# Expert walk with eight buffers for gathered rows and eight for results in place of four each

### Which function is being tuned?

```python
logits = jnp.einsum('btd,de->bte', X, Wg) + bg
topv, topi = jax.lax.top_k(logits, S)          # S = 2 of E = 8 experts
w = jax.nn.softmax(topv, axis=-1)
xs = X[:, :, None, :] * w[..., None]
out = X
for e in range(E):
    h = jax.nn.silu(jnp.einsum('btsd,dh->btsh', xs, W1[e])) * jnp.einsum('btsd,dh->btsh', xs, W3[e])
    y = jnp.einsum('btsh,hd->btsd', h, W2[e])  # D = 128, H = 512
    mask = (topi == e)[..., None]
    out = out + jnp.where(mask, y, 0.0).sum(axis=2)
...
x = x + 0.5 * _L1_ffn_ref(_layernorm(x, axis=-1), ...)
```

### What was edited?

Both rings grow from four to eight buffers, with a semaphore for each. `XG` grows in its place, and what is cut behind it (`XTt`, `SA`, `G32`, `GH`) moves up by 512 words. `YS` moves from the end of the arena to word 13344, where the attention keeps the low parts of its probabilities. The index tables at the end of the arena begin 512 words later. The order of the instructions in each stream stays.

```diff
         GRING = 3
-        XRING = 4
-        YRING = 4
+        XRING = 8
+        YRING = 8
...
-        assert used[0] <= ARENA - 1024
-        used[0] = ARENA - 1024
-        YS = carve([YRING, D], F32)
+        assert used[0] <= ARENA - 512
+        used[0] = ARENA - 512
         tile_ei = carve([64], I32)
...
         GL = carve([GRING, HB, P], F16)
+        used[0] = 13344
+        YS = carve([YRING, D], F32)
...
-        s_xg_in = [sem("xg_in0"), sem("xg_in1"), sem("xg_in2"), sem("xg_in3")]
+        s_xg_in = [sem("xg_in0"), sem("xg_in1"), sem("xg_in2"), sem("xg_in3"), sem("xg_in4"), sem("xg_in5"),
+                   sem("xg_in6"), sem("xg_in7")]
...
-        s_y_out = [sem("y_out0"), sem("y_out1"), sem("y_out2"), sem("y_out3")]
+        s_y_out = [sem("y_out0"), sem("y_out1"), sem("y_out2"), sem("y_out3"), sem("y_out4"), sem("y_out5"),
+                   sem("y_out6"), sem("y_out7")]
```

### Where does the old version spend its time?

One profiled execution on the slowest core, in us unless ns is written; L12 is line 12 of the kernel. 1 busy time (PEld: TensorE's weight loads), 2 busy tenths in 40 slices (PEclk: granted clock), 3 DMA queues, 4 the chain that ended last, 5 costly groups with the idle time before them and its releaser, 6 DMA issues.

```text
span 1028.9 us, 33896 instructions
## 1 busy us (share of the span) xinstructions
PE 905.3 (88%) x13160; PEld 644.9 (63%) x13160; DVE 799.8 (78%) x2394; ACT 680.0 (66%) x1187; POOL 738.0 (72%) x690
## 2 busy tenths in 40 slices
PE   5789999999999778889887999999999966888884
PEld 3467767767766555666554677777777754555663
DVE  6889988888899876856646898988888887844563
ACT  6688888888776456455555777877777744544453
POOL 5789899899877555566555988878878754555652
PEclk9999999999999889999988999999999988998997
DMA  5201001100120011112120000000000001121222
GB/s 149 83 2 43 13 33 44 32 15 2 38 70 3 2 30 49 38 42 83 37 63 7 2 3 2 13 3 2 13 3 9 7 2 35 37 42 38 83 63 80
DMA packets 21118, 33.79 MB, mean 33 GB/s; under 512 B 4578, under 2 KB 10466, under 8 KB 20964
## 3 DMA queue, kind: packets, MB, share of 16 engines
q1 hardware_dynamic: 14544, 19.29, 6.0%
q0 software_dynamic: 5888, 12.07, 4.5%
q10 hardware_dynamic: 532, 0.27, 0.1%
HBM read 22.44 MB, written 9.18 MB: 31 GB/s over the span
## 4 chain that ended last, share of the span: by engine, by line
PE 57%; DVE 23%; issue 7%; ACT 6%; POOL 3%; another core or an unknown queue 2%; DMA 1%; SPq 0%; DVEq 0%; POOLq 0%; ACTq 0%
PE ps L1771 8%; PE ps L1582 7%; PE ps L1584 6%; PE ps L1583 6%; DVE arena L1244 4%; PE ps L1801 4%; PE ps L1737 3%; PE ps L1802 3%; PE ps L1803 3%; PE ps L2006 3%; DVE arena L1552 2%; PE ps L1811 2%; PE ps L2020 2%; PE ps L1748 2%
## 5 line engine op out<-in xcount | busy, mean ns | idle before, releaser
L735 POOL TENSOR_TENSOR arena<-arena 128x1024 f16<-128x1024 f32 x190 | 345.0, 1816 | 97.5 <-ACT arena L928 86.7
L920 ACT ACTIVATE arena<-ps,lift 128x1024 f32<-128x1024 f32 (+1 forms) x192 | 186.9, 973 | 88.2 <-PE ps L1781 83.9
L1244 DVE CUSTOM_DVE_ANT_0 arena<-ps,mask_qk 128x512 bf16<-128x512 f32 (+3 forms) x512 | 224.5, 485 | 23.7 <-PE ps L1737 22.6
L782 POOL DMA_INDIRECT arena<-x_rows,arena x92 | 90.6, 985 | 105.7 <-PE ps L1981 65.1
L1771 PE MATMUL ps<-arena 64*128 64x512 f16 (+3 forms) x1536 | 149.2, 300 | 9.4 <-ACT arena L920 6.1
L1801 PE MATMUL ps<-arena 128*128 128x65 f16 x1280 | 131.5, 196 | 0.8 <-DVE arena L1268 0.7
L1802 PE MATMUL ps<-arena 128*128 128x64 f16 x1280 | 130.9, 194 | 0.0
L1803 PE MATMUL ps<-arena 128*128 128x65 f16 x1280 | 130.6, 194 | 0.0
L1801 PEld LDWEIGHTS ps<-arena 128*128 128x128 f16 x1280 | 117.6, 98 | 9.4 <-DVE arena L1268 1.2
L790 POOL DMA_INDIRECT y_rows<-arena x92 | 91.4, 993 | 44.6 <-issue 23.2
L1802 PEld LDWEIGHTS ps<-arena 128*128 128x128 f16 x1280 | 118.1, 99 | 0.3 <-issue 0.3
(11 more groups left out here) (269 smaller groups left out, 2726.6 us busy)
## 6 DMA issues: line engine op xcount, KB each, us to landing
stage<-in_L_ffn_W SPq DMA_DIRECT2D x4, 1024.0 KB, 5.4
arena<-y_rows SPq DMA_DIRECT2D x16, 256.0 KB, 3.2
x_rows<-XN SPq DMA_DIRECT2D x8, 256.0 KB, 2.2
arena<-x_rows,arena POOLq DMA_INDIRECT x92
y_rows<-arena POOLq DMA_INDIRECT x92
stage<-in_L_attn_Wkv SPq DMA_DIRECT2D x2, 512.0 KB, 6.6
out_x<-X SPq DMA_DIRECT2D x4, 256.0 KB
X<-in_L_attn_tokens SPq DMA_DIRECT2D x3, 256.0 KB, 5.1
```

The source lines that it names most:

```text
L735: g.tensor_tensor(PL[:, b, :, cols], P32[:, :, cols], PH[:, b, :, cols], ALU.subtract).then_inc(s_pl, 1)
L782: g.indirect_dma_start(XG[:, t % XRING, :], None, x_rows[t // HT], bass.IndirectOffsetOnAxis(ap=row_i[:, 0, t:t + 1], axis=0)).then_inc(s_ ...
L920: a_.activation(P32[:, :, UNIT_AT[u]:UNIT_AT[u] + UNIT_W[u]], ps[:, 4:6, 0:UNIT_W[u]], ACT.Exp, bias=lift[:]).then_inc(s_ex_p, 1)
L1244: v_.tensor_tensor_reduce(masked[:, x, 0:w], ps[:, 2 + x, at:at + w], mask_qk[:, CH - w:CH], 1.0, NEG, ALU.add, ALU.max, accum_out=MX[:, i ...
```

### What were the times without the change?

| | us |
|---|---|
| median of three runs | 1027.16 |
| lowest and highest | 1025.53, 1029.67 |
| the profiled execution, its own time | 1030.67 |
| its span in the trace | 1028.9 |
| TensorE busy | 905.3 (88%) |
| VectorE busy | 799.8 (78%) |
| GpSimd busy | 738.0 (72%) |
| ScalarE busy | 680.0 (66%) |
| 92 gathers (line 782) on GpSimd | 90.6 |
| 92 scatters (line 790) on GpSimd | 91.4 |

### What did the forecast say?

TensorE was taken to set the pace in both expert walks. If a third of two small waits were for buffers, the gain would be 6.5 us; about 1 us was taken, giving 1026 us, range 1019 to 1032 us.

### What happened to the run time?

The kernel now needs 2.0% more time.

The median rose from 1028.70 us (10 runs of the kernel before) to 1049.84 us (9 runs); the ratio is 1.0204, with a 95% interval of 1.0185 to 1.0223. The profiled execution took 1048.63 us, with a span of 1046.7 us.

The account below looks back on a forecast made before the run.

Parts of the forecast that it names:

- the 36.9 us that GpSimd waited for a free row buffer: Second expert walk, 29 pieces: GpSimd's largest wait there, which the change takes away; said to look like a lot.
- a wait for the result at the scatter: GpSimd in the expert walks: said to replace its wait for a free buffer at the gather, with the same eight-tile lag.
- The 2.8 us a tile: Expert walks: TensorE's pace, from two turned tokens 5.60 us apart; GpSimd close behind at some 2.56 us a tile.
- No buffer was waited for: Expert walks: gathers have about 8.5 us to land, result buffers over 8 us, so neither consumer should wait for a buffer.
- The end of the walk: Last scatter, begun at 1016.85 and released by ScalarE's result: eight buffers were said not to move that.
- The way to a slower end: Early gathers issued in a bunch crowd transfers; three more stalls of up to 2.9 us give about 1035 us.
- the 0.13 given to slower: Whole kernel: chance of slower by over 0.5%, beside 0.67 for within 0.5% and 0.20 for faster.

### Why was the prediction wrong?

**The main cause.** The wait that the eight row buffers took off GpSimd was its pause between pairs of transfers. Without it GpSimd issues its indirect transfers in runs of four, 0.30 us apart, and while such a run lasts TensorE's semaphore updates reach the other engines late: 141 of 494 recorded updates over 1 us after the matmul's end, against 96 of 488 before. ScalarE and VectorE start late, and the tiles take longer. Put back alone, with all sixteen buffers in place, the old wait of the gather gave 1027.71 us, a ratio of 0.9998 to the kernel before; the old kernel, with nothing changed but its gathers let go in pairs so that runs of four arise, took 1049.01 us against the 1049.84 us of the change.

**The step that failed.** The prediction called the 36.9 us that GpSimd waited for a free row buffer the wait of the engine that runs ahead, and so worth nothing. For the buffers that was right; that the wait also spaced GpSimd's transfers, and that their spacing acts on TensorE, was not seen. The prediction even said what would replace it, a wait for the result at the scatter, and that came about (52.1 us in the second walk). It took the one wait to be as harmless as the other. They differ in what they leave between the transfers: the old wait mostly allowed a gather and a scatter in a row (54 runs of two), the new one mostly two of each (29 runs of four).

**A sign in the rows that was read past.** In the kernel before, the turned token at 963.68 ended by its row at 963.96, GpSimd was free at 964.48, and yet the gather, said to wait for that token, began only at 965.39. The semaphore records put TensorE's update at 965.13, 1.17 us late. The lateness was there before the change; the change made it longer. A wait that outlives the end of its releaser by a microsecond was taken for a plain wait. The 2.8 us a tile of those rows was taken for TensorE's own pace, too. With the scatters left out of GpSimd, and so nearly all late updates gone, the median from one turned token to the next in the second walk was 2.52 us, against 2.89 us before and 3.15 us with the change.

**No buffer was waited for: right.** The prediction estimated some 8.5 us for a gather to land before its tile is turned. From the end of the issue to the turn the second walk had a median of 10.2 us before, and a gather landed a median 2.2 us after its issue, so four buffers were enough; with eight the 10.2 us became 12.8 us and nothing was gained. With eight result buffers alone the kernel took 1027.51 us, a ratio of 1.0005.

**The end of the walk: right about the wait, and the walk was longer.** The last scatter still follows ScalarE, with 0.74 us idle before it as before, but it begins 18.4 us later. Of that, 13.1 us had been lost by the last scatter of the first walk, 4.0 us went into the longer second walk, and the rest lies between the walks.

**The way to a slower end: wrong in cause and size.** Bunched early gathers were to crowd the transfers and add three stalls, to 1035 us. The old kernel with its gathers let go in pairs has four row buffers and no such bunch, and lost as much as the change. And the long stalls are no three accidents: late updates of over 1 us rose by 45 in the records, from 96 to 141, about one more for every second tile of the 92. The loss of 21.1 us is 0.23 us a tile on average (21.1 / 92), though in the two profiled executions the first walk lost three times as much as the second. The range of 1019 to 1032 us did not hold 1049.84 us, and the 0.13 given to slower was far too little.

**What stays open.** When the scatters were taken off GpSimd, their transfers also left its software queue for SyncE's hardware queue. So it is shown that runs of GpSimd's indirect transfers make TensorE's updates late, and that the same bytes written by SyncE do not; whether the issue itself or the packets of its queue hold the updates was not separated, nor where on their way they are held.

### What carries over to other kernels?

A wait of an engine that is ahead can be what spaces its work; before taking it away, look at what that engine will do in a row once it is free, and at who else then starts late. Where a consumer starts long after the end of the matmul that releases it, and on one core a wait is called remote or the chain passes through an unknown queue, compare the matmul's end with the time at which its semaphore was raised. Beside a loop like this one, try keeping GpSimd's indirect transfers apart: with every second one taken off GpSimd, and SyncE writing those results in plain order, the kernel took 0.961 of its time, while more buffers gave nothing. That kernel shows what the time holds and is no replacement, as the rows it writes are not the right tokens'.

### What did the runs show of the hardware?

A run is a row of GpSimd's indirect transfers with under 0.6 us between them, and a late update is counted to the last run that began before it. Single indirect transfers held nothing back: with the scatters left out of GpSimd and SyncE writing the results plainly (989.15 us), no update of over 0.4 us late fell to any of its 73 gathers that stood alone, nor to the 18 single transfers of the kernel before or the 20 of the changed one. With the scatters left out, none of the 215 updates recorded in the second walk's tiles after 845 us was over 0.4 us late. In the kernel before, runs of two had 99 updates that late, and the last of them came a median 0.65 us after the run's end; in the changed kernel its 29 runs of four had 164, the last a median 1.14 us after the run's end. The longest delay stands in a run of seven of the changed kernel, whose last issue ended at 524.69: an update came 6.58 us after its matmul's end, and ScalarE began the result that hung on it at 526.00, after 3.72 us of idle time.

Of TensorE, ScalarE and VectorE only TensorE had late updates. In both walks of the kernel before and after, no recorded update of ScalarE or VectorE came over 0.4 us after its instruction's end, and outside the walks no update of TensorE did.

Lateness can feed itself. The updates come out together, so two results follow each other closely, which gives GpSimd the next run of four: in the second walk of the changed kernel ScalarE began results at 943.90 and 946.00, 2.10 us apart, less than the 2.56 us from GpSimd's scatter at 944.45 to its next at 947.01. The next run of four began at 951.26, two tiles in 6.81 us, or 3.4 us a tile. It does not always go on so: the run after that held two transfers.
